# Feed-forward stages of a macaron block: queue order of three engines rewritten and fillers placed anew

### What does this kernel compute?

```python
def _layernorm(x, axis=-1, eps=1e-05):
    m = jnp.mean(x, axis=axis, keepdims=True)
    v = jnp.var(x, axis=axis, keepdims=True)
    return (x - m) / jnp.sqrt(v + eps)

def _coupling_net(h, w1, b1, w2, b2, w3, b3, w4, b4):   # widths 128, 64, 32, 1
    h = _gelu(h @ w1 + b1)
    h = _gelu(h @ w2 + b2)
    h = _gelu(h @ w3 + b3)
    return jax.nn.sigmoid(h @ w4 + b4)

def _global_net(h, w1, b1, w2, b2, w3, b3):             # widths 64, 32, 1
    h = _gelu(h @ w1 + b1)
    h = _gelu(h @ w2 + b2)
    return jax.nn.sigmoid(h @ w3 + b3)

def _twist(x):
    o_r, o_i, p_r, p_i = jnp.split(x, 4, axis=-1)
    return jnp.concatenate([p_r, -p_i, -o_r, o_i], axis=-1)

def _L0_ffn_ref(x, ...):
    gf = _global_net(x.mean(axis=1, keepdims=True), ...)
    out = x
    for _ in range(3):
        tf = _coupling_net(out, ...)
        combined = 0.7 * gf + 0.3 * tf
        coupling = 0.1 + adaptive_range * (combined - 0.5) * 2.0
        out = out + coupling * _twist(out)
    return out

x = x + 0.5 * ffn(_layernorm(x))      # first feed-forward stage
x = x + attention(_layernorm(x))      # 16 heads of width 8, rotary, softmax
x = x + 0.5 * ffn(_layernorm(x))      # second feed-forward stage, same weights
```

### What was edited?

Three queues of the feed-forward stages get another order; what is computed stays the same.

- TensorE, first cycle: both halves' transposes of x go ahead of the first layer in the second stage too; the four `both` products stand at other places, the last of them (`both(n, 1, 1)`) ahead of `layer4` of half 1 instead of in the second cycle; `layer3` of half 1 goes ahead of `layer4` of half 0.
- TensorE, second and third cycle: no filler ahead of the first transposes; the fillers are 6, 3, 2, 3, 7 (before, 3, 4, 3, 2, 3, 4, of which the second group only in the third cycle). The fillers at the start of the second stage are 3 and 4 instead of 5 and 6.
- ScalarE, first cycle: the small steps of the global net stand at other places.
- VectorE: `take_z`, `coupling` and `next_z` of half 1 go ahead of `keep_u` of half 0. At the end of the first stage, `coupling` of half 1 stands between the statistics and the aggregation of half 0, and the last step of half 0's variance behind `finish` of half 1.

```diff
@@ -53,8 +53,8 @@
 BLOCK = 2 * T * 2 * DH
 
 WARM = (9, 2, 1), 9, (2, 3, 2, 11), 6
-START_WARM = 5, 6
-CYCLE_WARM = 3, 4, 3, 2, 3, 4
+START_WARM = 3, 4
+CYCLE_WARM = 6, 3, 2, 3, 7
 RING = 3
 LAST = PAIRS - 1
 POOL_SPLITS = range(3, LAST)
@@ -382,6 +382,8 @@
                 for t in range(HALF_T * a, HALF_T * a + HALF_T):
                     last = nc.vector.bn_aggr(mv[:, t], stats[:, t])
                 last.then_inc(s(f"ln_mv{a}"), 1)
+
+            def variance(call, a):
                 dve.wait_ge(s(f"ln_mv{a}"), call + 1)
                 nc.vector.tensor_scalar(var[:, tiles(a)], mv[:, tiles(a), 1], EPS, None, ALU.add)\
                     .then_inc(s(f"ln_var{a}"), 1)
@@ -389,6 +391,7 @@
             def moments(call, a, src):
                 token_stats(call, a, src)
                 aggregate(call, a)
+                variance(call, a)
 
             def normalise(call, a, src):
                 dve.wait_ge(s(f"ln_rstd{a}"), call + 1)
@@ -469,24 +472,30 @@
                 dve.wait_ge(s("s0_done"), n + 1)
                 coupling(n, 0, 0)
                 next_z(n, 0, 0)
-                keep_u(n, 0)
                 take_z(n, 1)
                 coupling(n, 0, 1)
                 next_z(n, 0, 1)
-                next_u(n, 0)
-                keep_u(n, 1)
-                next_u(n, 1)
+                for a in range(2):
+                    keep_u(n, a)
+                    next_u(n, a)
                 for a in range(2):
                     coupling(n, 1, a)
                     next_z(n, 1, a)
                 for a in range(2):
                     add_second(n, a)
-                for a in range(2):
-                    coupling(n, 2, a)
-                    finish(n, a)
-                    if n == 0:
-                        dve.wait_ge(s(f"y_done{a}"), HALF_T)
-                        moments(1, a, xs[1])
+                coupling(n, 2, 0)
+                finish(n, 0)
+                if n == 0:
+                    dve.wait_ge(s("y_done0"), HALF_T)
+                    token_stats(1, 0, xs[1])
+                coupling(n, 2, 1)
+                if n == 0:
+                    aggregate(1, 0)
+                finish(n, 1)
+                if n == 0:
+                    variance(1, 0)
+                    dve.wait_ge(s("y_done1"), HALF_T)
+                    moments(1, 1, xs[1])
 
             nc.vector.memset(h3[64:65].rearrange("p a c -> p (a c)"), 1.0).then_inc(s("weights_ready"), 1)
             for a in range(2):
@@ -564,10 +573,12 @@
             dve.wait_ge(s("y2_done"), 1)
             token_stats(2, 0, xs[2])
             aggregate(2, 0)
+            variance(2, 0)
             residual(1)
             dve.wait_ge(s("y2_done"), 2)
             token_stats(2, 1, xs[2])
             aggregate(2, 1)
+            variance(2, 1)
             for a in range(2):
                 normalise(2, a, xs[2])
             feed_forward(1)
@@ -620,23 +631,23 @@
 
             def feed_forward(n):
                 first = CYCLES * n
-                take_xT(2 * n, 0)
+                for a in range(2):
+                    take_xT(2 * n, a)
                 if n == 0:
-                    take_xT(2 * n, 1)
                     act.wait_ge(s("weights_ready"), 2)
                     act.wait_ge(s("small_in"), 16)
-                    gelu1(first, 0)
-                else:
-                    gelu1(first, 0)
-                    take_xT(2 * n, 1)
-                gelu1(first, 1)
+                for a in range(2):
+                    gelu1(first, a)
+                global1(n)
                 gelu2(first, 0)
-                global1(n)
+                if n:
+                    global2(n)
                 gelu2(first, 1)
+                if n == 0:
+                    global2(n)
                 gelu3(first, 0)
-                global2(n)
+                global3(n)
                 tanh(first, 0)
-                global3(n)
                 gelu3(first, 1)
                 tanh(first, 1)
                 for it in range(first + 1, first + CYCLES):
@@ -784,49 +795,43 @@
                 transpose_x(2 * n, 0)
                 if n:
                     keep_warm(START_WARM[0], P)
-                    layer1(n, 0)
-                    transpose_x(2 * n, 1)
+                transpose_x(2 * n, 1)
+                if n:
                     keep_warm(START_WARM[1], P)
-                else:
-                    transpose_x(2 * n, 1)
-                    layer1(n, 0)
-                layer1(n, 1)
+                for a in range(2):
+                    layer1(n, a)
                 if n == 0:
                     pe.wait_ge(s("rest_in"), 16)
+                global1(n)
                 layer2(first, 0)
-                global1(n)
+                both(n, 0, 0)
                 layer2(first, 1)
+                global2(n)
                 layer3(first, 0)
-                global2(n)
-                both(n, 0, 0)
+                both(n, 0, 1)
+                global3(n)
+                layer3(first, 1)
                 layer4(first, 0)
-                global3(n)
-                both(n, 0, 1)
-                layer3(first, 1)
                 both(n, 1, 0)
+                both(n, 1, 1)
                 layer4(first, 1)
                 fill = CYCLE_WARM
                 for c in range(1, CYCLES):
                     it = first + c
-
-                    keep_warm(fill[0], P)
                     for k in range(HALF_T):
                         turn_z(n, c, 0, k)
-                    if c > 1:
-                        keep_warm(fill[1], P)
-                    else:
-                        both(n, 1, 1)
+                    keep_warm(fill[0], P)
                     layer2(it, 0)
                     for k in range(HALF_T):
                         turn_z(n, c, 1, k)
-                    keep_warm(fill[2], P)
+                    keep_warm(fill[1], P)
                     layer3(it, 0)
                     layer2(it, 1)
+                    keep_warm(fill[2], P)
+                    layer4(it, 0)
                     keep_warm(fill[3], P)
-                    layer4(it, 0)
+                    layer3(it, 1)
                     keep_warm(fill[4], P)
-                    layer3(it, 1)
-                    keep_warm(fill[5], P)
                     layer4(it, 1)
 
             pe.wait_ge(s("warm_ready"), 1)
```

### Where does the old version spend its time?

The page is one execution under the profiler, slowest core; times in us unless marked ns, Lnnn a source line. Parts: engine busy times, 40 slices in busy tenths (PEclk is TensorE's granted clock), DMA queues, the critical chain, the costliest instruction groups (busy, mean ns, idle before and its releaser), DMA issues.

```text
span 113.8 us, 2038 instructions; the slowest of 8 cores (113.2 to 113.8 us)
## 1 busy us (share of the span) xinstructions
PE 100.1 (88%) x739; PEld 47.9 (42%) x739; DVE 75.4 (66%) x182; ACT 71.5 (63%) x158; POOL 47.5 (42%) x94
## 2 busy tenths in 40 slices
PE   6978988986979598999899999999999987998880
PEld 2235646634923333432223322213445645755650
DVE  0581686395649979998998989692413484178652
ACT  4127355662184389999999998999977304635550
POOL 8971298942059999930101010100000045068970
PEclk9999999999999999999999999999999999999998
DMA  2942000000000000000000000000000000000002
GB/s 72 158 116 87 0 0 6 0 3 0 0 3 3 0 0 6 0 0 0 0 6 0 0 0 0 6 0 0 0 0 0 6 0 0 0 0 0 9 0 92
DMA packets 1018, 1.63 MB, mean 14 GB/s; under 512 B 112, under 2 KB 752, under 8 KB 1008
## 3 DMA queue, kind: packets, MB, share of 16 engines
q1 hardware_dynamic: 720, 0.99, 3.3%
q10 hardware_dynamic: 288, 0.51, 1.9%
HBM read 1.23 MB, written 0.26 MB: 13 GB/s over the span
## 4 chain that ended last, share of the span: by engine, by line
PE 48%; DVE 17%; ACT 14%; POOL 9%; DMA 5%; issue 4%; SPq 0%; DVEq 0%; POOLq 0%; ACTq 0%
PE ps L932 11%; DVE nmax L526 6%; ACT probs L698 6%; PE ps L916 6%; DMA smalls<-small 5%; PE ps L744 4%; PE ps L721 4%; PE ps L894 3%; PE ps L757 3%; PE ps L867 3%; PE ps L751 3%; PE ps L737 2%; PE ps L762 2%; PE ps L731 2%; DVE stats L377 2%
## 5 line engine op out<-in xcount | busy, mean ns | idle before, releaser
L526 DVE TENSOR_REDUCE nmax<-ps 128x2 f32<-128x1024 f32 x32 | 37.5, 1218 | 4.0 <-PE ps L894 4.0
L698 ACT ACTIVATE probs<-ps 128x512 f32<-128x512 f32 x64 | 33.6, 612 | 3.0 <-PE ps L916 2.8
L721 PE MATMUL ps<-warm 128*128 128x128 bf16 (+1 forms) x139 | 26.6, 310 | 1.1 <-POOL warm L278 1.1
L916 PE MATMUL ps<-qmst,qkst 64*128 64x512 bf16 x64 | 17.5, 381 | 0.7 <-ACT qmst L581 0.2
L932 PE MATMUL ps<-probs,vst 128*32 128x512 f32 (+1 forms) x160 | 16.9, 516 | 0.2
L721 PEld LDWEIGHTS ps<-warm 128*128 128x128 bf16 x139 | 12.1, 108 | 9.8 <-issue 4.2
L894 PE MATMUL ps<-qkst 64*128 64x512 bf16 x64 | 13.3, 382 | 0.8 <-DVE qkst L517 0.6
L283 POOL TENSOR_TENSOR rstd<-var,minus_half 128x2 f32<-128x2 f32 x6 | 4.2, 707 | 22.5 <-DVE var L386 22.4
L916 PEld LDWEIGHTS ps<-qmst,qkst 64*128 64x128 bf16 x64 | 5.0, 93 | 13.9 <-ACT probs L698 10.4
L867 PE MATMUL ps<-ident_bf,tok 128*128 128x128 bf16 x96 | 8.1, 220 | 2.4 <-POOL tok L255 1.5
L364 POOL CAST tok<-nmax 128x8 bf16<-128x8 f32 x4 | 0.9, 218 | 20.6 <-DVE nmax L526 20.6
(11 more groups left out here) (102 smaller groups left out, 154.4 us busy)
## 6 DMA issues: line engine op xcount, KB each, us to landing
larges<-large SPq DMA_DIRECT2D x1, 384.0 KB, 3.0
smalls<-small ACTq DMA_DIRECT2D x1, 369.0 KB, 6.0
out<-x SPq DMA_DIRECT2D x2, 128.0 KB, 1.7
smalls<-small SPq DMA_DIRECT2D x1, 196.0 KB, 5.7
x<-x ACTq DMA_DIRECT2D x1, 128.0 KB, 3.4
x<-x SPq DMA_DIRECT2D x1, 128.0 KB, 3.2
```

What stands on the lines that cost most here:

```text
L526: nc.vector.tensor_reduce(nmax[:, p, lt], ps[:, bank:bank + 2, :], AX_X, ALU.max, negate=True).then_inc(s("s_used"), 1)
L698: nc.scalar.activation(probs[:, of % SLOTS, S * at:S * at + S], ps[:, bank, :], ACT.Exp, scale=SCALE)\
L721: nc.tensor.matmul(ps[:, bank, 0:columns], warm[:, 0:P], warm[:, 0:columns], start=True, stop=True)
L916: last = nc.tensor.matmul(ps[:, bank, :], qkst[rows, p, 1, P * at:P * at + P], qmst[rows, p, :], start=True, stop=True)
```

### How fast was the old version?

| | before |
|---|---|
| median of 3 runs | 115.65 us (115.52 to 115.69) |
| the profiled execution's own time | 115.62 us |
| its span in the trace, slowest core | 113.8 us (113.2 to 113.8 over the cores) |
| TensorE matmul busy | 100.1 us (88%), 739 matmuls |
| VectorE busy | 75.4 us (66%) |
| ScalarE busy | 71.5 us (63%) |
| GpSimd busy | 47.5 us (42%) |
| fillers (L721), within TensorE's busy time | 26.6 us, 139 matmuls |
| chain that ended last | TensorE 48%, VectorE 17%, ScalarE 14%, GpSimd 9% |

### Did it help?

New time over old: 0.9904, so faster.

| | before | after |
|---|---|---|
| median time | 115.72 us (18 runs) | 114.84 us (18 runs) |
| ratio | | 0.9904, 95% interval 0.9879 to 0.9929 |
| span of a core whose clock holds, median | 113.5 us | 112.1 us |
| the 7 runs in which no core's mean granted clock was 0.986 or lower | | 114.12 to 114.56 us |

What follows compares the result with a forecast made beforehand. Latency and queue order were taken to bound the feed-forward stages, with no engine full. From 115.65 us, minus 1.0 us in the second stage and 0.3 us in the first gave 114.35 us, range 113.6 to 115.2.

Steps and rivals of the forecast that it cites:

- that sum: Whole kernel: 115.65 us minus 1.0 us in the second stage and 0.3 us in the first gives 114.35 us.
- one step, on the clock: Fillers: as many or more, fitting in gaps of about 0.9 us, so no fall of the clock and little delay.
- the main term: Second stage: half 1's fourth first-layer product moved ahead, its transposes at about 101.8, 1.0 us earlier, the last factor likewise.
- Second stage, forecast 1.0 us: Last coupling factor, which sets the end at 110.82, about 1.0 us earlier with half 1's transposes; GpSimd must follow.
- Two terms on the way: Second stage: half 1's transposes 1.0 us earlier, and the first coupling factor, at 100.22 before, 0.45 us earlier.
- its last twist be in time: Second stage, GpSimd: 0.7 us from earlier factor and removed idle; last twist, with 0.35 us of slack, still in time.
- First stage, forecast 0.3 us: First stage, end set by GpSimd: 0.26 us idle at 18.07 and about 0.1 us of waits go; minus 0.3 us.
- VectorE's interleaved end: End of the first stage: interleaving removes about 0.1 us of waits.
- That the first factor would hardly move: First stage: first factor hardly moves, as one product now stands ahead of layer 2 of half 1.
- the rival: First cycle: 0.6 us products fill TensorE, first factor 0.3 us later in both stages, passed on whole: 116.2 us; slower 0.08.

### Why was the prediction right?

The forecast was 114.35 us, faster, and 114.84 us were measured. The size of the gain on a core whose clock holds was met (1.3 us forecast, 1.4 us measured), in part by luck: several parts of that sum were off in opposite directions, the second stage ended on another path than thought, and one step, on the clock, failed.

**The main cause is half 1's fourth first-layer product, `both(n, 1, 1)`.** It stood in TensorE's second cycle, so VectorE could make half 1's next value only late, and half 1's transposes, blocked in TensorE's queue, held up half 0's third layer and GpSimd's next state with it. Moved ahead of half 1's fourth layer in the kernel before, together with VectorE's new order (half 1's new value ahead of half 0's copy) and fillers in its old place, it brought the kernel from 115.37 to 114.53 us: 0.43 us up to the last factor of the second stage, and 0.35 us in the first. Put back by itself in the changed kernel, with VectorE's new order kept, it cost 0.9 us of span, and every old wait came back: VectorE 0.66 us for the product, TensorE 0.42 us for the value, GpSimd 0.26 us for the factor. The prediction named this as the main term.

**Second stage, forecast 1.0 us, measured 0.94 us**: the last coupling factor came 17.62 us after the stage's first transpose before, 16.68 us after. Two terms on the way were too large. Half 1's transposes were to come 1.0 us earlier and came 0.75 us earlier (half 0's third layer, which was said to run 0.6 us after its gelu ended before the change, ran 0.69 us after it). The first coupling factor was to come 0.45 us earlier and came 0.25 us earlier. That term was a difference of two things seen as one: both halves' transposes ahead of the first layer, with fewer fillers, save 0.67 us (with the old start put back, half 0's first layer between the halves' transposes, the factor came at 7.44 instead of 6.77 us), but the rest of the first cycle's new order, products and half 1's third layer ahead of half 0's fourth, costs 0.42 us (7.44 against 7.02 us before). GpSimd's state of the second cycle came 0.54 us earlier, where 0.7 was forecast.

The forecast let the last factor follow half 1's layers and asked of GpSimd only that its last twist be in time. It was, but by 0.07 us instead of 0.36 us, and the twist was not what bound. In the changed kernel the chain that ends last leaves the first factor through GpSimd's states, and then through VectorE's factor and update of half 0, to the last factor. This is why the old start of the second stage, put back, cost its 0.66 us whole at the last factor, and why the last factor came at 16.80 instead of 16.68 us on three of eight cores, where GpSimd's twist took 1.07 instead of 0.96 us.

**First stage, forecast 0.3 us, measured 0.4 us** (19.55 to 19.13 us from its first transpose to the first one behind it, medians of eight cores; between cores that began alike 0.5 us, 19.60 to 19.13, and 0.65 us, 19.55 to 18.90), by other terms than thought. VectorE's interleaved end was put at 0.1 us and is 0.36 us: with the old order alone put back, the time from its wait for GpSimd's state to the next transposes rose from 4.09 to 4.45 us. In the old order each short step of half 0's variance was waited for; in the new one half 1's factor and update lie in those waits. GpSimd's idle of 0.26 us went, as forecast, and on most cores its next twist took 0.96 instead of 1.05 us. That the first factor would hardly move was too kind: cores that began alike show it 0.1 to 0.3 us later (6.08 to 6.18 us, and 6.14 to 6.42 us, after the first transpose), with a product of 0.6 us ahead of half 1's second layer and half 1's third layer ahead of half 0's fourth. So the rival, that the products fill TensorE in the first cycle, delay the first factor by 0.3 us and GpSimd passes it on whole, was a real mechanism, of 0.42 us in the second stage without the new start; the new start outweighed it there, and the shorter waits behind it in the first.

**The step that failed: the fillers, and no fall of the clock.** It was argued from the number of fillers inside the cycles. What counted lies outside them. Behind the first stage TensorE runs nine wide fillers and idles 1.15 to 1.3 us until the next transposes, and on some executions of a core its granted clock then drops from 1.0 to half, from 2.4 to 1.2 GHz, for 3 to 4 us, through the attention's projections. In the profiled execution of the changed kernel one core fell so at 27.5 us and had 113.1 us, another fell at 8 us, where TensorE waits for the loads, and had 113.8 us; the others had 111.8 to 112.2 us. Windows of these two cores:

```profile
core 4: us, PE busy (x) PEld busy (x) DVE busy (x) ACT busy (x) POOL busy (x), PEclk, DMA share, GB/s
24.00:27.00 3.00, 1.59 (x7) 0.53 (x5) 2.60 (x14) 0.74 (x3) 1.42 (x2) 1.00 0.00 0
27.00:31.00 4.00, 4.00 (x21) 3.87 (x20) 1.57 (x6) 0.38 (x1) 0.00 (x0) 0.57 0.00 0
```

```profile
core 7: us, PE busy (x) PEld busy (x) DVE busy (x) ACT busy (x) POOL busy (x), PEclk, DMA share, GB/s
5.00:8.00 3.00, 2.01 (x8) 0.77 (x8) 2.66 (x16) 0.43 (x2) 1.78 (x4) 1.00 0.39 113
8.00:11.50 3.50, 3.50 (x14) 2.12 (x14) 0.92 (x3) 1.92 (x5) 1.19 (x4) 0.52 0.28 104
```

The Trainium skill says of this (TensorE: Matmul & The Clock Gate, "What's actually happening"): "the default state is throttled, and activity releases the throttle." The rows fit it: the clock stands at half right behind a stretch in which TensorE was busy for 1.59 of 3.00 us, and for 2.01 of 3.00 us, and it is back at 1.00 from 31 and from 11.5 us on, behind stretches in which TensorE was busy throughout. They don't say which core is hit: with 7 fillers the two cores with the longest idle, 1.72 us, kept their clock.

As eight cores run and the slowest counts, a fall on 8% of the core executions reaches about every second run; the runs without one lay at 114.12 to 114.56 us, around the forecast; their median is 114.26 us, that of all 14 runs 114.61 us, so the falls account for some 0.35 us. That more idle behind the stage makes it happen more often was shown by changing the fillers there and nothing else, on one chip: 13 of 48 core executions with 1.6 us of idle (114.80 us), 1 of 40 with 1.15 to 1.3 us (114.13 us), 0 of 32 with 0.7 us (114.02 us); with 0.3 us, on another chip, 0 of 48 and 113.92 us. With nine fillers and the old end of the first stage, whose idle is 1.5 us, it was 37 of 96.

**What stays open.** The kernel before idles 1.13 to 1.14 us there, and 0 of its 304 core executions had a mean clock of 0.986 or lower. The changed kernel, over three sets of runs, showed 14 of 200. Its idle is longer on some cores, 1.27 to 1.29 us on 7 of the 24 profiled, and the one profiled core that fell there was one of these seven, at 1.28 us. Whether these 0.13 us make the difference is not shown: the kernel with the old start of the second stage has such a core too and showed 0 of 48, and so did the kernel before with that one product moved, at 1.2 us; at 14 of 200, some 3 of 48 would have been expected. In executions without a profile only the mean clock is known, so it can't be said which falls were those of the loads and which those of the idle.

### What carries over to other kernels?

When two chains share in-order queues, look for the row of the lagging chain that waits for an instruction another chain's order put late, and move that one; here it gave most of the gain nearly alone, while the rest of the new order cost 0.42 us that another edit had to buy back. Then look again at which chain ends last: with the layers faster, GpSimd's chain from the first factor set the end of the stage. Where the slowest of eight cores is the metric, read every core's granted clock before a median is explained: an idle of TensorE that costs nothing by itself was followed here by half the clock and 0.5 to 1.4 us of span on some of the cores. Interleave the end of a chain of short dependent steps on VectorE with the other half's work: 0.36 us here for no change of computation.

### What did the runs show of the hardware that was not expected?

- Idles of TensorE of only 1.5 to 1.7 us, with fillers right before them, came with a low mean clock in 37 of 96 and 13 of 48 core executions; the four of them that were profiled had half the clock at 27 to 31 us, right behind the idle. At 1.15 to 1.3 us it was 14 of 200 in the changed kernel, at 0.9 us 0 of 48, at 0.85 us and less 0 of 80.
- One fall at 27 to 31 us cost the core 0.5 to 1.4 us of span (112.6 us with 7 fillers, 113.1 us with 9, 113.2 to 113.6 us with the old end of the stage, against 112.1 to 112.2 us); the one at 8 to 11.5 us cost 1.7 us (113.8 us).
- GpSimd's twist of 0.78 us took 1.05 us and 1.17 us where VectorE's updates ran beside it, before. In the changed kernel the first of the two fell on one of two values, from core to core: 0.96 us, with VectorE's add at 0.65 us, or 1.07 us, with the add at 0.41 us, where the add started 0.02 to 0.03 us after the twist instead of 0.03 to 0.05 us. The second way made GpSimd's state, and all behind it, 0.13 us later.
